# Product of probabilities and context rows in three fp16 passes, low halves made on VectorE

**Profile.** The page is one execution under the profiler, slowest core; times in us unless marked ns, Lnnn a source line. Parts: engine busy times, 40 slices in busy tenths (PEclk is TensorE's granted clock), DMA queues, the critical chain, the costliest instruction groups (busy, mean ns, idle before and its releaser), DMA issues.

```text
span 851.2 us, 20921 instructions
## 1 busy us (share of the span) xinstructions
PE 788.5 (93%) x7117; PEld 588.4 (69%) x7118; DVE 618.5 (73%) x1308; ACT 495.4 (58%) x1599; POOL 410.9 (48%) x559
## 2 busy tenths in 40 slices
PE   5688899789999999999999999789999999999994
PEld 5356667566776777767767766667767777777773
DVE  3886798977888887887887877656687555555553
ACT  2378568657877868868868865825433333333331
POOL 2012235967636646655555652244466444454444
PEclk9898999989999999999999999999999999999998
DMA  8905721003003003013002001123467544432431
GB/s 265 327 10 172 244 41 33 1 1 105 8 3 105 6 16 93 3 30 83 1 30 82 2 20 57 51 71 49 77 130 143 104 82 70 71 64 53 69 65 19
DMA packets 58790, 60.74 MB, mean 71 GB/s; under 512 B 8912, under 2 KB 52560, under 8 KB 58704
## 3 DMA queue, kind: packets, MB, share of 16 engines
q1 hardware_dynamic: 42976, 42.19, 17.9%
q0 software_dynamic: 14304, 16.87, 11.6%
q10 hardware_dynamic: 1424, 0.55, 0.3%
HBM read 36.28 MB, written 25.13 MB: 72 GB/s over the span
## 4 chain that ended last, share of the span: by engine, by line
PE 61%; DVE 18%; ACT 13%; issue 4%; DMA 1%; POOL 1%; SPq 0%; ACTq 0%; DVEq 0%; POOLq 0%
PE banks L1737 15%; PE banks L1602 12%; PE banks L1640 10%; PE banks L1755 8%; ACT big L1007 7%; PE banks L1670 4%; DVE big L1210 3%; PE banks L1622 3%; PE banks L1745 2%; PE banks L1654 2%; PE banks L1730 2%; DVE nmax L1197 2%; DVE big L1191 2%; ACT big L1015 2%; ACT big L999 1%
## 5 line engine op out<-in xcount | busy, mean ns | idle before, releaser
L937 POOL DMA_INDIRECT out<-big,mn x78 | 121.4, 1556 | 130.2 <-DVE big L1488 114.4
L1640 PE MATMUL banks<-mn,big 128*128 128x256 f16 x1536 | 179.5, 274 | 3.3 <-DVE big L1210 3.3
L1007 ACT ACTIVATE big<-big,nmax 128x64 f32<-128x64 f32 x512 | 170.2, 337 | 11.5 <-DVE nmax L1197 10.9
L1640 PEld LDWEIGHTS banks<-mn,big 128*128 128x128 f16 x1536 | 150.9, 98 | 27.9 <-issue 3.9
L1737 PE MATMUL banks<-big,mn 128*128 x936 | 165.2, 313 | 4.3 <-DVE mn L1480 2.4
L1602 PE MATMUL banks<-xt_hi,mn 128*128 128x512 f16 x512 | 159.0, 382 | 6.4 <-DVE mn L1157 5.7
L1079 ACT ACTIVATE mn<-banks,t_sc 128x352 f32<-128x352 f32 x78 | 43.3, 555 | 163.0 <-PE banks L1737 162.9
L1737 PEld LDWEIGHTS banks<-big,mn 128*128 128x128 f16 x936 | 90.0, 98 | 41.9 <-issue 7.0
L982 ACT ACTIVATE big<-banks 128x1024 f16<-128x1024 f32 x64 | 64.9, 1014 | 84.0 <-PE banks L1602 84.0
L1484 DVE TENSOR_TENSOR mn<-banks,mn 128x384 f16<-128x384 f32 x78 | 43.5, 558 | 91.9 <-ACT mn L1073 91.7
L906 POOL TENSOR_TENSOR big<-big,rinv 128x1024 f32<-128x1024 f32 x32 | 60.9, 1904 | 81.8 <-DVE rinv L1204 72.6
(11 more groups left out here) (227 smaller groups left out, 1291.3 us busy)
## 6 DMA issues: line engine op xcount, KB each, us to landing
mn<-expert_rows SPq DMA_DIRECT2D x78, 129.0 KB, 2.1
big<-in_w_gu_t SPq DMA_DIRECT2D x8, 704.0 KB, 6.8
out<-x_res SPq DMA_DIRECT2D x8, 512.0 KB, 3.0
x_res<-in_x SPq DMA_DIRECT2D x7, 512.0 KB, 8.6
expert_rows<-big SPq DMA_DIRECT2D x17, 129.0 KB, 3.3
big<-in_wq_t SPq DMA_DIRECT2D x4, 512.0 KB, 11.8
ctx_t_s<-in_ctx_t SPq DMA_DIRECT2D x8, 256.0 KB, 3.1
ctx_s<-in_ctx SPq DMA_DIRECT2D x8, 256.0 KB, 3.7
```

What stands on the lines that cost most here:

```text
L937: pool.indirect_dma_start(out_rows, bass.IndirectOffsetOnAxis(ap=xg[i][:, D + 1:D + 2].bitcast(I32), axis=0), ys[i], None, bounds_check=B ...
L1007: e = act.activation(one, one, ACT.Exp, bias=nmax[:, i:i + 1], accum_out=rsum[:, i:i + 1])
L1640: mm = pe.matmul(acc[:, j, :], o[:, hh, j * P:(j + 1) * P], w[:, h, :], start=(h == 0 and n == 0 and j % 2 == 0), stop=(h == H - 1 and n = ...
```

**Old kernel.**

- median of 3 runs: 851.23 us (851.11 to 853.09)
- the profiled execution: 853.01 us, span 851.2 us
- TensorE (PE) busy: 788.5 us, 93%
- VectorE (DVE) busy: 618.5 us, 73%
- ScalarE (ACT) busy: 495.4 us, 58%
- GpSimd (POOL) busy: 410.9 us, 48%

**Computes.**

```python
# x (64,64,256), ctx (64,64,128), 16 heads of 128, 8 kv heads
h = layernorm(x)
q = h @ Wq;  k = ctx @ Wk;  v = ctx @ Wv          # k, v repeated for 2 heads each
attn = softmax(where(mask, q k^T / sqrt(128), -inf))
x = x + tanh(g_xattn) * ((attn @ v) @ Wo)
h = layernorm(x)
routing = softmax(h @ gate_w.T + gate_b) + expert_bias
# the best 2 of 8 experts for each token: silu(gate) * up, then down
x = x + tanh(g_ffn) * sum_e(comb_e * ((silu(h @ Wg_e) * (h @ Wu_e)) @ Wd_e))
```

**Modification.** The transposed probabilities in PSUM are no longer copied as fp32. ScalarE writes their high halves in fp16, times 1024, and VectorE makes the low halves from the same PSUM banks by two instructions a pass. VectorE also makes high and low halves of the masked context rows once a group, by two instructions more; the token mask carries 1/1024. The head outputs become three fp16 products that add up in PSUM where there was one fp32 product. The fp32 context rows have one buffer where they had two. Three small tiles move into other memory, with no other effect.

```diff
-                    act.activation(pt, sp_ps.rearrange("p a (j n) -> p j a n", j=J), ACT.Copy).then_inc(s_pta, 1)
+                    act.activation(pt_hi, probs_ps, ACT.Copy, scale=PT_SCALE).then_inc(s_pta, 1)
...
                 def context_rows(g, sc):
+                    b = g % 2
+                    if g >= 2:
+                        dve.wait_ge(s_pv, 2 * Q * (g - 1))
                     for j in range(J):
-                        m = dve.tensor_scalar(ctx_s[g % 2][:, j, :], ctx_s[g % 2][:, j, :], scale_of[:, sc:sc + 1], mask_tok[:, g * J + j:g * J + j + 1],
+                        m = dve.tensor_scalar(ctx_s[:, j, :], ctx_s[:, j, :], scale_of[:, sc:sc + 1], mask_tok[:, g * J + j:g * J + j + 1],
                                               ALU.mult, ALU.mult)
                     m.then_inc(s_crow, 1)
+                    dve.wait_ge(s_crow, CR * g + 1)
+                    dve.tensor_copy(ctx_hi[b][:], ctx_s[:]).then_inc(s_crow, 1)
+                    dve.wait_ge(s_crow, CR * g + 2)
+                    dve.tensor_tensor(ctx_lo[b][:], ctx_s[:], ctx_hi[b][:], ALU.subtract).then_inc(s_crow, 1)
...
+                def probs_low(v):
+
+                    dve.wait_ge(s_pta, v + 1)
+                    for hp in range(HP):
+                        p = dve.scalar_tensor_tensor(out=pt_lo[:, :, hp], in0=probs_ps[:, :, hp], scalar=PT_SCALE, in1=pt_hi[:, :, hp],
+                                                     op0=ALU.mult, op1=ALU.subtract)
+                    p.then_inc(s_ptl, 1)
...
                     if more:
                         xm_low(u + 1, 1)
+                    if u >= 1:
+                        probs_low(u - 1)
...
                 def scores(u):
...
                     if u >= 2:
-                        pe.wait_ge(s_pta, u - 1)
+                        pe.wait_ge(s_ptl, u - 1)
...
                 def head_outputs(v, shared=None):
...
                     if v % Q == 0:
-                        pe.wait_ge(s_crow, g + 1)
-                    pe.wait_ge(s_pta, v + 1)
+                        pe.wait_ge(s_crow, CR * (g + 1))
+                    pe.wait_ge(s_ptl, v + 1)
+                    b = g % 2
...
-                            for b2 in range(2):
-                                rows = slice(b2 * S, (b2 + 1) * S)
-                                mm = pe.matmul(xo_ps[:, 2 * half + b2, jj * 256:(jj + 1) * 256], ctx_s[g % 2][rows, j, :], pt[rows, j, :, :],
-                                               start=True, stop=True)
+                            for n, (c, p) in enumerate(((ctx_hi[b], pt_hi), (ctx_lo[b], pt_hi), (ctx_hi[b], pt_lo))):
+                                for b2 in range(2):
+                                    rows = slice(b2 * S, (b2 + 1) * S)
+                                    mm = pe.matmul(xo_ps[:, 2 * half + b2, jj * 256:(jj + 1) * 256], c[rows, j, :], p[rows, j, :, :],
+                                                   start=(n == 0), stop=(n == 2))
```

More of the change, by code:

```diff
@@ L56, in bass_flamingo_gated_block @@
     XM_SCALE = 2.0 ** -19
+    PT_SCALE = 2.0 ** 10
     NEG = -1.0e30
@@ L83, in bass_flamingo_gated_block @@
         mask_rows = sb("mask_rows", [TILES, P], U8)
-        mask_rows_f = sb("mask_rows_f", [TILES, P])
         mask_tok = sb("mask_tok", [P, TILES])
@@ L147, in bass_flamingo_gated_block @@
         sm = [take(HP * GT).rearrange("p (a n) -> p a n", a=HP) for _ in range(2)]
-        pt = take(HP * GT).rearrange("p (j a n) -> p j a n", j=J, a=HP)
+        pt_hi, pt_lo = (take(HP * GT // 2).bitcast(F16).rearrange("p (j a n) -> p j a n", j=J, a=HP) for _ in range(2))
         o_hi = take(HU * GT // 2).bitcast(F16).rearrange("p (h n) -> p h n", h=HU)
         o_lo = take(HU * GT // 2).bitcast(F16).rearrange("p (h n) -> p h n", h=HU)
+        mask_rows_f = o_hi.rearrange("p h n -> p (h n)")[0:TILES, 0:2 * P].bitcast(F32)
         ctx_t_s = sb("ctx_t_s", [P, GT])
@@ L153, in bass_flamingo_gated_block @@
         ctx_t_lo = [sb(f"ctx_t_lo{i}", [P, GT], F16) for i in range(2)]
-        ctx_s = [sb(f"ctx_s{i}", [P, J, C]) for i in range(2)]
+        ctx_s = sb("ctx_s", [P, J, C])
+        ctx_hi = [sb(f"ctx_hi{i}", [P, J, C], F16) for i in range(2)]
+        ctx_lo = [sb(f"ctx_lo{i}", [P, J, C], F16) for i in range(2)]
         mask_u = [sb(f"mask_u{i}", [P, GT], U8) for i in range(2)]
@@ L205, in by_head @@
             return xo_ps[:, bank, :].rearrange("p (j h t) -> p h j t", j=2, h=HU)
+        probs_ps = sp_ps.rearrange("p a (j n) -> p j a n", j=J)
         def o_view(o, bank):
@@ L261, in bass_flamingo_gated_block @@
         s_pt = sem("probs_transposed")
-        s_pta = sem("pt_copied")
+        s_pta = sem("pt_high_ready")
+        s_ptl = sem("pt_low_ready")
         s_pv = sem("head_outputs_done")
@@ L369, in bass_flamingo_gated_block @@
         t_row_i = sb("t_row_i", [P, TF], I32)
-        t_sc = [sb(f"t_sc{i}", [P, TF]) for i in range(3)]
+        t_sc = [fm_rows[:, i * TF:(i + 1) * TF] for i in range(3)]
         tail_i = sb("tail_i", [P, NR], I32)
@@ L431, in over_j @@
             return v.unsqueeze(1).to_broadcast([P, J, v.shape[-1]])
+        CR = 3
         IOTAS = 18
@@ L762, in load_group @@
                         sp.wait_ge(s_cscale, g)
+                        sp.wait_ge(s_crow, CR * g)
                     if g >= 2:
-                        sp.wait_ge(s_pv, 2 * Q * (g - 1))
                         sp.wait_ge(s_mbias, g - 1)
                     sp.dma_start(ctx_t_s[:], ctx_t_groups[g]).then_inc(s_ctx[b], 16)
-                    sp.dma_start(ctx_s[b][:], ctx_tiles[g]).then_inc(s_ctx[b], 16)
+                    sp.dma_start(ctx_s[:], ctx_tiles[g]).then_inc(s_ctx[b], 16)
                     sp.dma_start(mask_u[b][:], mask_groups[g].to_broadcast([P, GT])).then_inc(s_ctx[b], 16)
@@ L1236, in _ @@
                 dve.wait_ge(s_mrows, 16)
-                dve.tensor_copy(mask_rows_f[:], mask_rows[:]).then_inc(s_mrf, 1)
+                dve.tensor_copy(mask_rows_f, mask_rows[:]).then_inc(s_mrf, 1)
                 xt_low(0)
@@ L1278, in _ @@
                 dve.wait_ge(s_mt, 1)
-                step(dve.tensor_copy(mask_tok[:], banks[:, 0, 0:TILES]))
+                step(dve.tensor_scalar(mask_tok[:], banks[:, 0, 0:TILES], 1.0 / PT_SCALE, None, ALU.mult))
                 dve.sem_inc(s_mtok)
@@ L1446, in _ @@
                         step(dve.tensor_scalar(tile_scales[:, 2, :], tile_scales[:, 2, :], 2.0 ** 31, consts[:, 1:2], ALU.mult, ALU.mult))
+                probs_low(Q * G - 1)
                 r = G - 2
@@ L1650, in probs_t @@
                     else:
-                        pe.wait_ge(s_pta, v)
+                        pe.wait_ge(s_ptl, v)
                     for hp in range(HP):
@@ L1683, in _ @@
                         pe.wait_ge(s_mrf, 1)
-                        pe.transpose(banks[:, 0, 0:TILES], mask_rows_f[:], ident[0:TILES, 0:TILES]).then_inc(s_mt, 1)
+                        pe.transpose(banks[:, 0, 0:TILES], mask_rows_f, ident[0:TILES, 0:TILES]).then_inc(s_mt, 1)
                     if more:
@@ L1799, in tiles @@
                         down(TF - 1, many - 1, e[many - 1], False)
-                pe.wait_ge(s_pta, Q * G)
+                pe.wait_ge(s_ptl, Q * G)
                 rows_t(0, 0, 1)
```

**Outcome.** The kernel now needs 4.0% more time.

The changed kernel takes 886.8 us (883.6 to 888.5, 4 runs) against 851.2 us for the kernel before in the same comparison, a ratio of 1.0405 (95% interval 1.0377 to 1.0433): slower by 35.6 us. The forecast was 858 us, with 870 as its upper end.

What follows compares the result with a forecast made beforehand. The prediction took TensorE to bound the kernel, busy 61.83 of 62 us a group. Six full groups at plus 1.5 to 2 us, 10 us, less about 3 us in the first passes, gave 858 us, between 842 and 870.

Steps and rivals of the forecast that it cites:

- The direction: Whole kernel: slower by over 0.3%, chance 0.62; within 0.3%, 0.10; faster by over 0.3%, 0.28.
- the sizes of the instructions: fp16 product 1.4 us a pass; VectorE's low halves of probabilities 1.3 us a pass, its context-row work 1.5 us a group.
- The saving of some 0.5 us: On TensorE, fp16 product 1.4 us against fp32 product 2.00 us: some 0.5 us saved a pass, 2 us a group.
- the waits come to about 4 us a group against 2 us saved, plus 1.5 to 2 us: Full groups: TensorE waits 2.8 us in the fourth pass, 1 to 1.5 us in the next; six groups add 10 us.
- less about 3 us saved in the first passes: First passes, ahead of the six full groups: the change saves about 3 us there.
- The way to the other side: VectorE's idle time makes up fourth-pass stalls; TensorE keeps 0.5 us in 32 passes less a few waits: about 840 us.

**Why the prediction was wrong.**

**The main cause.** The change makes the kernel 35.6 us slower (886.8 against 851.2 us) because it gives VectorE 1.28 us of low halves in each of 32 passes and 1.12 us of splitting the context rows in each group, in stretches where TensorE already took VectorE's results the moment they were ready, or already waited for them; in the early passes TensorE's clock fell as well. With both additions taken out, and the three fp16 products kept, the kernel took 846.8 us, 5.6 us less than the kernel before; putting back the split of the context rows alone gave 858.5 us (11.7 more), the low halves of the probabilities alone 873.3 us (26.4 more). The forecast had 7 us more than before, the measurement 35.6. Of the 28.6 us between them about 17.6 lie in the first eight passes, 7 in the full groups and 4 after pass 28.

**The direction was right, and so were the sizes of the instructions.** The fp16 product was put at 1.4 us a pass; the trace has 1.42 us from its first product to the next operation, against 1.93 us before. The saving of some 0.5 us came to 0.51, though the forecast's own 2.00 less 1.4 us would be 0.6. The low halves were put at 1.3 us and took 1.28; the split of the context rows was put at 1.5 us and took 1.12. The Trainium skill, "VectorE: DVE Perf Modes", in its section on the TRN2 errata, gives 120 cycles plus one per element at 0.96 GHz for an operation that reads PSUM; worked out for 512 columns that is an estimate of 0.66 us for each of the two instructions of a pass, and by that rule the trace agrees, with 0.68 us.

**The step "the waits come to about 4 us a group against 2 us saved, plus 1.5 to 2 us" was mis-sized.** The forecast had TensorE wait some 4 us a group. The group period rose by 2.9 us (62.13 to 65.04). The waits are 2.40 us before the router's logits, 1.44 us in the first pass and 0.86 us before x M, 4.7 us together. The forecast took the first and second of them, at 2.8 and 1 to 1.5 us, and missed the third. That third wait, and 0.25 us of the second, are there even when VectorE has no more work than before: a faster TensorE runs into the low halves of the outputs. So of 2 us saved a group only 0.65 were ever to be had with VectorE as it was (62.13 to 61.48 us in the run with neither low half). The saving was counted in full and the waits from a trace in which TensorE was still the slower one. The five full groups come to 17.1 us here, with 4.7 us in the first of them; six at 1.5 to 2 had been put at 10.

**The step "less about 3 us saved in the first passes" had the wrong sign.** No row of the trace stood behind it, and it is the largest miss: passes 1 to 8 (counted from 0) lost 14.6 us. In pass 2 TensorE's idle time before the head outputs grew from 2.42 to 4.24 us, and then its granted clock was 0.50 for five microseconds; in pass 3 it was idle 3.49 us, with 0.50 again after it. With useless products put into just these waits the clock stayed at 1.00, and passes 1 to 4 took 51.83 us: 4.4 us less than in the changed kernel's trace, and 2.3 less than in the trace of a run with the same instructions up to there, where the clock came back sooner. The other 3.1 of the 7.5 us lost between them are the waits. In pass 7, the first with the router's logits, the wait before them grew from 6.67 to 9.74 us. The clock fell behind it in both kernels (0.52 from 170 to 175 us before, 0.50 from 186 to 190 us after). The Trainium skill, "TensorE: Matmul & The Clock Gate", section "HAM oscillation — how this bites in real kernels", describes this for waits on DMA: waits between bursts of products let the clock fall to half, and the next burst starts slow. By that rule the changed kernel's trace agrees, with 0.50 after the wait of 4.24 us. A wait of 2.4 us at the same place was followed by 1.00 in the kernel before and by 0.50 in the run with the split of the context rows alone. The forecast took no price for the clock.

**The end was left out.** The forecast has no term for it. After the last pass the low halves and the router's choice stand ahead of the first expert product: TensorE was idle 1.53 us there before and 3.96 us after, and ahead of the last logits 1.05 before and 3.16 after. From pass 31 to that product the time grew by 3.7 us (22.06 to 25.75). TensorE's timeline at that product, before and then after:

```profile
561.86 1.07 PE L1737 MATMUL banks<-big,mn 128*128 x6 [1.53 <-DVEq L603]
...
597.45 1.94 PE L1764 MATMUL banks<-big,mn 128*128 x6 [3.96 <-DVEq L610]
```

**The way to the other side did not come about.** It had VectorE's idle time absorb the stalls of the fourth pass. In a full group of the kernel before, VectorE's two longest waits, 2.55 and 1.96 us, lie in the second and third pass, where it waits for the exponentials; the two longest stalls lie in the fourth and first pass. Each engine has a fixed order, so the idle time doesn't reach them. Making the low halves after the router's split in the fourth pass, and not ahead of it, gave 878.9 us (ratio 1.0315 against 1.0405). So about three quarters of the loss are not the order, and of the 7.9 us gained at least 2.1 aren't the order's either, as they lie in early passes where the two kernels have the same instructions. VectorE's longest wait in that group, in its timeline before:

```profile
328.95 0.25 DVE L1204 RECIPROCAL rinv<-rsum 128x16 f32<-128x16 f32 x1 [2.55 <-ACT big L1007]
```

**What to carry to other kernels.**

When work is taken from the engine that bounds a kernel and given to its nearest supplier, count the supplier's work in the passes where it has no gap, at full price, and the saving only up to the next wait that the faster engine runs into; here 2 us a group shrank to 0.65 before the added work was even counted. Look at the start and the end of the kernel by themselves: here another 1.3 us a pass fell where the engine already waited 2.4 us, and a fallen clock came on top. An average idle share (VectorE's 10 of 62 us) says little, as long as it isn't known in which pass it lies.

**What the hardware showed beside this.**

- The clock also fell without a long idle stretch, and not every time. In the run with the split of the context rows alone, the wait of 1.21 us before the logits was followed by a clock of 0.74 in one group and by 1.00 in another. The fall lay across the border of two periods, which took 63.41 and 63.46 us against 62.66, so one fall cost about 1.5 us. The windows of that run around the fall, in time order:

```profile
298.00:303.00 5.00, 4.16 (x39) 3.48 (x36) 4.93 (x11) 5.00 (x19) 0.00 (x0) 1.00 0.19 52
303.00:308.00 5.00, 4.61 (x88) 3.83 (x89) 3.38 (x9) 2.25 (x6) 2.85 (x2) 0.74 0.23 68
```

What tells the two kinds of place apart was not tried.
- Two fp16 products on 64 rows each, one on either half of the array, ran at the pace of one: 24 products in 1.42 us make 0.12 us for a pair, and a single 128x256 product on the whole array adds 0.116 us of busy time (126.6 us over 1092). Each of the eight fp32 products before left two records; 16 records from 344.68 to 346.61 us make 0.24 us for a pair of records. Three fp16 pairs thus replace two fp32 record pairs at three quarters of the time.
- The same instruction of VectorE on SBUF took 0.43 us as a rule (the conversion of the context rows) and 1.67 us once, in the group where GpSimd was busy for 14.4 of 15 us. The scaling of the context rows took 1.10 us as a rule and 5.98 us there; in the kernel before it was slow in the same group too. What GpSimd did in that stretch was not varied, so the link is argued and not shown.
